# Transposing quantised activations by DMA instead of TensorE in a gated cross-attention and feed-forward block

## The diff under test

`xq` is transposed to `xqT` by two DMA transposes from SBUF to SBUF, one for each 128 tokens, issued by SyncE once `xq` is ready and the last `f1` of the previous row has read `xqT`. TensorE's eight transposes and ScalarE's copy are gone, and their place in the rotation of the PSUM banks is left empty. `f1` waits for the transposes to have landed.

```diff
-            xqT_psum = sem("xqT_psum")
-            xqT_ready = sem("xqT_ready")
+            xqT_landed = sem("xqT_landed")
...
-            ("k", 2, 0, sig.k_lo, DT, 3), ("s2", 0, 3, sig.sc2_ready, 1, 1), ("xqT", 0, 2, sig.xqT_ready, 1, 1),
+            ("k", 2, 0, sig.k_lo, DT, 3), ("s2", 0, 3, sig.sc2_ready, 1, 1), ("pad", 0, None, None, 0, 0),
...
-                if live(t, lag):
+                if lag is not None and live(t, lag):
...
@@ SyncE, iteration, after the load of xin and before the stores of the result
+                if live(t, 2):
+                    sp.wait_ge(sig.xq_ready, t - 1)
+                    sp.sem_inc(sig.passed, 1)
+                    if due(FCH * (t - 2)):
+                        sp.wait_ge(sig.f1_psum, FCH * (t - 2))
+                        sp.sem_inc(sig.passed, 1)
+                    for tt in range(TT):
+                        sp.dma_start_transpose(xqT[:, :, tt * P:(tt + 1) * P], xq[:, tt, :]).then_inc(sig.xqT_landed, 16)
@@ TensorE
-            def quantised(t):
-                pe.wait_ge(sig.xq_ready, t - 1)
-                if free := bank_free(t, "xqT", 0):
-                    pe.wait_ge(*free)
-                ps = bank("xqT", 0).bitcast(BF16).rearrange("p (c n) -> p c n", c=DT)
-                for c in range(DT):
-                    for tt in range(TT):
-                        mm = nc.tensor.transpose(ps[:, c, tt * P:(tt + 1) * P], xq[:, tt, c * P:(c + 1) * P], identb[:, :])
-                mm.then_inc(sig.xqT_psum, 1)
...
             def f1(t, j):
-                pe.wait_ge(sig.xqT_ready, t - chunk_lag(j) + 1)
+                pe.wait_ge(sig.xqT_landed, 16 * TT * (t - chunk_lag(j) + 1))
...
                 if c:
-                    quantised(t)
                     first_units(t)
@@ ScalarE
-            def quant_copy(t):
-                act.wait_ge(sig.xqT_psum, t - 1)
-                if due(FCH * (t - 2)):
-                    act.wait_ge(sig.f1_psum, FCH * (t - 2))
-                nc.scalar.activation(xqT[:, :, :].rearrange("p c n -> p (c n)"), bank("xqT", 0).bitcast(BF16), ACT.Copy).then_inc(sig.xqT_ready, 1)
...
                 if c:
-                    quant_copy(t)
                     unit_rows(t)
@@ VectorE, first_quant, before it writes xq
-                if due(b):
-                    dve.wait_ge(sig.xqT_psum, b)
+                if due(16 * TT * b):
+                    dve.wait_ge(sig.xqT_landed, 16 * TT * b)
```

## The computation

```python
def act_quant(x):
    scale = 127.0 / jnp.clip(jnp.max(jnp.abs(x), axis=-1, keepdims=True), 1e-05)
    return jnp.clip(jnp.round(x * scale), -128, 127) / scale
...
x = x + jnp.tanh(g_xattn[0]) * attention(ctx_1024, layernorm(x), ...)
h = layernorm(x)
h = einsum('bsd,hd->bsh', act_quant(h), weight_quant(w1))    # 512 -> 2048 features
h = silu(depthwise_conv1d(h, conv_w, conv_b))                # 3 taps along the tokens
h = einsum('bsd,hd->bsh', act_quant(h), weight_quant(w2))    # 2048 -> 512 features
x = x + jnp.tanh(g_ffn[0]) * h
```

## The kernel as it stood

| | |
|---|---|
| median of 3 runs | 2409.92 us (2409.56 to 2411.09) |
| the profiled execution's own time | 2409.45 us |
| its span in the profile | 2407.7 us |
| TensorE busy | 2290.2 us, 95% of the span |
| VectorE busy | 2111.7 us, 88% |
| ScalarE busy | 1604.5 us, 67% |
| GpSimd busy | 871.9 us, 36% |
| chain of waits that ended last, by engine | TensorE 71%, VectorE 16%, issue 8%, ScalarE 4%, DMA 1% |
| mean rate of the DMA engines | 35 GB/s |

### Its profile

The page is one execution under the profiler, slowest core; times in us unless marked ns, Lnnn a source line. Parts: engine busy times, 40 slices in busy tenths (PEclk is TensorE's granted clock), DMA queues, the critical chain, the costliest instruction groups (busy, mean ns, idle before and its releaser), DMA issues.

```text
span 2407.7 us, 45526 instructions
## 1 busy us (share of the span) xinstructions
PE 2290.2 (95%) x15176; PEld 1342.3 (56%) x15176; DVE 2111.7 (88%) x3789; ACT 1604.5 (67%) x2922; POOL 871.9 (36%) x847
## 2 busy tenths in 40 slices
PE   5899999999999999999999999999999999999854
PEld 2456655565555555555555556555555655565432
DVE  4668998999989899998999999899999989998886
ACT  5647666777766677776667767666776766677620
POOL 2302443332344333234433324443332444333343
PEclk9999999999999999999999999999999999999976
DMA  7010110011111001111000111100011110000000
GB/s 245 19 36 19 36 36 28 15 32 37 36 37 36 28 10 36 37 36 37 32 24 19 36 37 36 37 27 28 19 36 37 36 37 27 27 19 18 19 18 18
DMA packets 46332, 83.22 MB, mean 35 GB/s; under 512 B 9184, under 2 KB 9184, under 8 KB 45536
## 3 DMA queue, kind: packets, MB, share of 16 engines
q1 hardware_dynamic: 43440, 71.36, 9.0%
q10 hardware_dynamic: 2608, 8.39, 0.9%
HBM read 62.96 MB, written 16.78 MB: 33 GB/s over the span
## 4 chain that ended last, share of the span: by engine, by line
PE 71%; DVE 16%; issue 8%; ACT 4%; DMA 1%; POOL 0%; DVEq 0%; SPq 0%; ACTq 0%; POOLq 0%
PE gen L379 10%; PE gen L380 10%; PE gen L381 10%; PE gen L574 9%; PE pv_ps L458 8%; PE gen L565 8%; PE pT_ps L444 8%; PE sim_ps L432 5%; DVE nmax L967 3%; DVE late L1073 2%; DVE amaxc L1086 2%; DVE late L1077 2%; PE gen L470 1%; DVE late L1066 1%; DVE wT L926 1%
## 5 line engine op out<-in xcount | busy, mean ns | idle before, releaser
L1291 POOL TENSOR_SCALAR late<-late,cw,cb 128x256 f32<-128x256 f32 x512 | 432.3, 853 | 598.4 <-DVE late L1066 521.0
L1309 POOL TENSOR_TENSOR late<-late,sc 128x1024 f32<-128x1024 f32 x126 | 323.3, 2588 | 494.1 <-ACT sc L781 494.1
L709 ACT ACTIVATE probs<-sim_ps,nbias 128x512 f32<-128x512 f32 x512 | 346.8, 685 | 116.8 <-DVE nbias L971 116.4
L967 DVE TENSOR_REDUCE nmax<-sim_ps 128x2 f32<-128x1024 f32 x256 | 311.4, 1216 | 56.7 <-PE sim_ps L432 55.4
L715 ACT ACTIVATE probs<-probs,rinv 128x512 f32<-128x512 f32 x512 | 340.0, 716 | 16.3 <-DVE rinv L978 16.3
L725 ACT ACTIVATE pT<-pT_ps 128x1024 f32<-128x1024 f32 x256 | 260.9, 1019 | 121.0 <-PE pT_ps L444 117.2
L444 PE MATMUL pT_ps<-identf,probs 128*128 128x128 f32 x2048 | 277.2, 279 | 2.6 <-ACT probs L715 2.6
L565 PE MATMUL gen<-xqT,wT 128*128 128x256 bf16 x2048 | 269.2, 276 | 6.9 <-DVE late L1066 4.0
L444 PEld LDWEIGHTS pT_ps<-identf,probs 128*128 128x128 f32 x2048 | 227.2, 142 | 75.8 <-issue 51.8
L1073 DVE SCALAR_TENSOR_TENSOR late<-late,cw 128x256 f32<-128x256 f32 x512 | 241.8, 512 | 28.9 <-issue 28.6
L458 PE MATMUL pv_ps<-pT,v 128*64 128x256 f32 x2048 | 250.2, 387 | 0.0
(11 more groups left out here) (122 smaller groups left out, 4161.3 us busy)
## 6 DMA issues: line engine op xcount, KB each, us to landing
cin<-in_ctx SPq DMA_DIRECT2D x32, 512.0 KB, 3.4
xin<-in_x SPq DMA_DIRECT2D x32, 512.0 KB, 3.7
late<-in_x SPq DMA_DIRECT2D x32, 512.0 KB, 3.8
out<-late SPq DMA_DIRECT2D x64, 256.0 KB, 2.2
late<-in_L_ffn_w ACTq DMA_DIRECT2D x1, 4096.0 KB, 17.8
wT<-in_L_xattn_Wkv SPq DMA_DIRECT2D x1, 2048.0 KB, 11.8
late<-in_L_ffn_w ACTq DMA_DIRECT2D x1, 2048.0 KB, 8.8
wT<-in_L_ffn_w ACTq DMA_DIRECT2D x1, 2048.0 KB, 8.3
```

The costliest lines, as they stand in the source:

```text
L709: nc.scalar.activation(probs[:, s % 2, h, :], sim_ps[:, h, :], ACT.Exp, bias=nbias[:, s % 2, h:h + 1], scale=SIM_SC, accum_out=psums[:, s ...
L967: nc.vector.tensor_reduce(nmax[:, s % 2, :], sim_ps[:, :, :], AX.X, ALU.max, negate=True).then_inc(sig.max_ready, 1)
L1291: nc.gpsimd.tensor_scalar(y[:, c, :], u[:, j % 4, c % 2, 1:S + 1], cw[:, c, 1:2], cb[:, c:c + 1], ALU.mult, ALU.add) \
```

## Expected

TensorE was taken to bound the kernel. With X = 6.5, 32 rows at 0.9 us add 29 us, giving 2439 us; the forecast was 2440 us, between 2392 and 2600 us.

## On the chip

About level: a run takes 0.28% more time than it did.

| | before | with the change |
|---|---|---|
| median | 2410.21 us (17 runs, 2408.34 to 2412.51) | 2417.41 us (17 runs, 2409.87 to 2425.43) |
| ratio | | 1.0028, 95% interval 1.0018 to 1.0038 |
| profiled execution, span | 2407.7 us | 2415.0 us |
| TensorE busy | 2290.2 us | 2278.1 us |
| VectorE busy | 2111.7 us | 2127.1 us |

The kernel became slower by 7.2 us, 0.3%, and its runs spread over 15.6 us where those of before spread over 4.2 us. TensorE has 12.1 us less to do, and the span is 7.3 us longer.

What follows compares the result with a forecast made beforehand.

Steps and rivals of the forecast that it cites:

- X - 5.60: Per batch row: estimated landing time of both DMA transposes, less the 5.60 us from xq ready to f1's start before.
- the term of 29 us: Wait for the DMA transposes before f1: 32 rows at 0.9 us each with X = 6.5, added to the kernel.
- the time of the pieces: Within the DMA transposes: 1024 pieces of 256 bytes over 16 engines at 60 to 80 ns, 4 to 5 us.
- 0.45 us a row, 14 us: TensorE's queue time for the eight removed transposes, gained in each of 32 rows; at most 20 us by busy time.
- ScalarE's copy is worth nothing: Removing the 1.02 us ScalarE copy in each row was given no gain, as ScalarE is busy 67% of the span.
- A new wait in TensorE's queue is nearly all lost: TensorE, busy 95% of the span, has little waiting, so waits added to its queue lengthen the kernel almost fully.
- faster only if the transposes land within 5 us: Opposite case: pieces pipeline like a plain store, the wait is hidden, kernel at 2396 us; faster by over 0.2% had 0.36.

## Review

### Why the kernel came out slower, and not for the reason forecast

The main cause: taking 34 instructions out of TensorE's program ahead of its loop moved the head of the loop close to the end of a 16 KB block of code. The loop holds two batch rows. After each jump back TensorE ran dry and waited 1.2 to 2.2 us for the next block, twelve times, 21.4 us in all. With 34 cheap instructions put back at the head of TensorE's program, and nothing else changed, the waits vanished and the kernel took 2400.66 us in place of 2417.41, 0.4% under the kernel before. With 222 such instructions (256 - 34) at the head of the kernel before, which has no DMA transpose, its loop stood at the same place in a block, and twelve waits of 20.2 us in sum appeared. With 17 put back in the changed kernel it went to 2442.23 us. The transposition itself paid; the place of the code took more than the gain.

The Trainium skill, "Runtime: NRT & Kernel Launch", in "Instruction fetch mechanics", says that code is fetched in blocks of 16 KiB, 256 instructions, and that "Branching breaks sequential prefetch". The trace agrees: packets of 16 KB start 1.0 and 4.3 us behind the jump, and TensorE's wait ends 1.4 us after the second has landed.

Point by point:

- *"The two DMA transposes land X = 5 to 7 us after the activations are ready, likeliest 6.5; each row then costs X - 5.60, 29 us in all."* This is the step that failed. Each lands 2.4 us after its issue, and the second is issued 1.2 us after the first. Where TensorE stood waiting for them, near the end, the first matmul of the first linear layer (`f1`) started 3.94 us after the quantised activations (`xq`) were ready (2294.84 to 2298.78 us). Inside the loop nothing waited: `f1` started 5.07 us after `xq`, so the term of 29 us was nothing there. The term that was too large is the time of the pieces: 1024 pieces of 256 bytes was right, but a packet took 20 ns and not 60 to 80. The Trainium skill, "Advanced Engine Details and Errata", in "X-Bar Transpose (TRN2)", says that transposing DMAs are as fast as ordinary ones. The time to landing is near that here, 2.4 us for a transpose of 128 KB and 2.2 for a plain store of 256 KB; the rate is not, up to 225 GB/s while the pieces of the transposes moved, and up to 403 in the 12 us from a jump on, with plain stores and loads.
- *"TensorE bounds the kernel, so what leaves its queue is gained: 0.45 us a row, 14 us."* Nearly right, where the code lies well. Rows took 70.0 and 71.1 us in turn before, and 69.5 and 70.7 us with the change and the 34 put back: 9.7 us in 24 rows, 0.40 us each. The last rows gave 1.5 us back. There TensorE waits for each `xq`, and the DMA path took 3.94 us to the first matmul of `f1` where transposes and copy had taken 2.3. In all 9.6 us were gained and not 14. Replacing the DMA transposes by a ScalarE copy that leaves the transposition out, with the 34 put back, took another 4.3 us off the whole kernel.
- *"ScalarE's copy is worth nothing, since ScalarE is 67% busy."* Not isolated. With the 34 put back, a ScalarE copy of the same size in place of the DMA transposes lengthened the 24 rows by only 0.8 us (1684.0 against 1683.2), which bears it out.
- *"A new wait in TensorE's queue is nearly all lost."* Too strong. The 21.4 us of waiting for code stood where TensorE would have waited 12.2 us for ScalarE's exponentials and VectorE's maxima anyway. Net 9.2 us were lost. The 24 rows of the changed kernel are 14.8 us longer than with the 34 put back; two stretches of 3.4 us at 1.2 GHz, worth up to 1.7 us each, account for another 3.4 us, and some 2 us remain unexplained. The same sum comes out closer elsewhere: 11.0 us against 10.8 measured in the kernel before with 222 instructions added, and 40.5 against 40.8 with 17 put back.
- *"Slower, likeliest 2440 us; faster only if the transposes land within 5 us, and then 2396 us."* The transposes did land within 5 us, so by the prediction's own condition the kernel should have become faster, and with the 34 put back it did, 2400.66 us. That the direction came out as forecast was luck: it came through a mechanism that was not named, and at a quarter of the size. No term covered what a shorter program does to the fetch of its loop.

What stays open: with the loop in its bad place, the DMA transposes cost 11.7 us (2417.41 against 2405.76), and in its good place 4.3 us. In the profiles the waits for code sum to 21.4 us with them and 18.4 without, with two low-clock stretches against one. The block waited for landed on average 5.9 us after the jump with the transposes and 5.6 without, which over twelve jumps is about that difference. But with the 34 put back it landed after 5.3 us with them and 6.0 without, so these records do not show that the transposes, which ended some 15 us before the jump, delay it. No run isolates it.

### What to carry to other kernels

When a kernel with a loop is edited, every instruction added or removed ahead of the loop moves its head against the 16 KB blocks of code, so a small change of time may not be the work of the edit's own mechanism. Here it was 17 us of 2400. Look for a wait put down to "issue" in front of an instruction that has no semaphore, always the same time after a jump back; some cheap instructions ahead of the loop show in one run whether it is that, and must be enough of them, as 17 made it worse where 34 cured it. Two DMA transposes of 128 KB each needed 3.9 us from their input to the first use of their output here. Behind 5.1 us of other work on TensorE they cost nothing; where nothing stood in between, as in the last rows, their latency showed.

### What the runs showed of the hardware that was not expected

- Two DMA transposes SBUF to SBUF, each 128 tokens by 512 bf16, issued back to back from one queue: 1.2 us of the queue each, landed 2.4 us after issue, in packets of 256 bytes that took 20 ns each.
- TensorE's jump back at the loop's end takes its sequencer 3.3 to 4.0 us, which the queued matmuls hide. In the changed kernel the second block of code lands 5.1 to 6.5 us after the jump. Some 24 instructions ran from the jump to the wait, so no more than that were left in the block, and TensorE was through with them before.
- The clock fell to 1.2 GHz for 3.4 us behind two of the four waits of 2.2 us in the changed kernel, and behind all twelve of 2.1 to 3.0 us with 17 instructions put back. Behind the twelve of 1.2 to 1.9 us in the kernel before with 222 instructions added it did not fall.
- A semaphore increment at the head of TensorE's program cost 0.153 us.
